# Where the inverse square roots of a Mamba-2 stage's two norms are taken: GpSimd powers or VectorE Newton steps

**Profile.** One profiled execution on the slowest core, in us unless ns is written; L12 is line 12 of the kernel. 1 busy time (PEld: TensorE's weight loads), 2 busy tenths in 40 slices (PEclk: granted clock), 3 DMA queues, 4 the chain that ended last, 5 costly groups with the idle time before them and its releaser, 6 DMA issues.

```text
span 3913.9 us, 63880 instructions
## 1 busy us (share of the span) xinstructions
PE 3368.3 (86%) x22787; PEld 2147.7 (55%) x22802; DVE 2962.4 (76%) x6366; ACT 1945.8 (50%) x4750; POOL 1136.4 (29%) x1183
## 2 busy tenths in 40 slices
PE   7799999999886296877989978788999999997765
PEld 3366666666554143664556655465666566664444
DVE  6798999989756867454367766768988888886668
ACT  4466666666552142431144434535666566663455
POOL 1633033215410200000011121113656565664110
PEclk9899999999997598988989998899999999998887
DMA  2222222222211010001000000112222222122000
GB/s 71 58 74 58 69 63 68 57 63 64 48 38 47 0 36 24 2 2 64 1 22 1 1 33 2 60 65 83 77 73 76 75 76 81 66 81 77 1 1 22
DMA packets 240232, 183.97 MB, mean 47 GB/s; under 512 B 117744, under 2 KB 216432, under 8 KB 239024
## 3 DMA queue, kind: packets, MB, share of 16 engines
q1 hardware_dynamic: 239920, 179.90, 15.2%
HBM read 164.61 MB, written 15.20 MB: 46 GB/s over the span
## 4 chain that ended last, share of the span: by engine, by line
PE 63%; DVE 26%; ACT 5%; issue 5%; SPq 0%; DMA 0%; POOL 0%; DVEq 0%; ACTq 0%; POOLq 0%
PE ps L310 22%; PE ps L3286 5%; PE ps L2912 3%; PE ps L3274 3%; PE ps L502 2%; PE ps L2958 2%; PE ps L580 1%; PE ps L2695 1%; DVE hMX L3031 1%; PE ps L3265 1%; PE ps L1972 1%; PE ps L2918 1%; PE ps L2171 1%; DVE daq L732 1%; PE ps L316 1%
## 5 line engine op out<-in xcount | busy, mean ns | idle before, releaser
L310 PE MATMUL ps<-xT,min 128*128 128x512 f32 (+1 forms) x1072 | 496.1, 608 | 11.8 <-DVE macc L3426 11.4
L3426 DVE SCALAR_TENSOR_TENSOR macc<-ps,mcw,macc 128x508 f32<-128x508 f32 (+2 forms) x408 | 302.6, 742 | 80.5 <-ACT macc L3353 70.8
L3527 POOL TENSOR_TENSOR mSQ<-mSQ,mtn 128x512 f32<-128x512 f32 x128 | 234.6, 1833 | 331.2 <-ACT mtn L3378 331.1
L310 PEld LDWEIGHTS ps<-xT,min 128*128 128x128 f32 (+1 forms) x1072 | 191.0, 189 | 228.2 <-issue 205.7
L3520 POOL TENSOR_TENSOR mE<-mE,mCB 128x1024 f32<-128x1024 f32 x128 | 302.2, 2361 | 44.4 <-DVE mE L3436 26.4
L3436 DVE TENSOR_TENSOR_SCAN mE<-mE,mid 128x1024 f32<-128x1024 f32 x128 | 300.1, 2344 | 0.0
L3031 DVE TENSOR_REDUCE hMX<-ps 128x2 f32<-128x512 f32 x256 | 165.4, 686 | 110.3 <-PE ps L2918 109.6
L3286 PE MATMUL ps<-mwo,macc 128*128 128x256 f32 x1024 | 243.0, 380 | 5.4 <-DVE macc L3443 5.3
L3374 ACT ACTIVATE mtn<-ps,mcol 128x64 f32<-128x64 f32 x1024 | 222.9, 334 | 2.8 <-PE ps L3265 2.8
L826 POOL TENSOR_TENSOR dTB<-did,dNB 128x1024 f32<-128x1024 f32 (+1 forms) x10 | 29.1, 2912 | 664.7 <-DMA dNB<-d_N 600.4
L2998 ACT ACTIVATE hE<-ps 128x512 f32<-128x512 f32 x256 | 139.0, 595 | 156.2 <-PE ps L2912 156.2
(11 more groups left out here) (597 smaller groups left out, 8261.2 us busy)
## 6 DMA issues: line engine op xcount, KB each, us to landing
mE<-m_decay SPq DMA_DIRECT2D x128, 512.0 KB, 3.5
dwk<-in_L_attn_Wk SPq DMA_DIRECT2D x64, 128.0 KB, 2.3
dwq<-in_L_attn_Wq SPq DMA_DIRECT2D x64, 128.0 KB, 2.3
dwv<-in_L_attn_Wv SPq DMA_DIRECT2D x64, 128.0 KB, 2.3
dwg<-in_L_attn_Wg SPq DMA_DIRECT2D x64, 128.0 KB, 2.4
dwo<-in_L_attn_Wo SPq DMA_DIRECT2D x64, 128.0 KB, 2.6
min<-in_m_in SPq DMA_DIRECT2D x2, 4096.0 KB, 18.2
d_N<-dNT SPq DMA_DIRECT2D x256, 16.0 KB, 1.5
```

What stands on the lines that cost most here:

```text
L310: t = pe.matmul(out, w[:, j, :], self.c.xT[:, j, blk(g, 512)], start=j == 0, stop=j == 1)
L3426: x = dve.scalar_tensor_tensor(out=acc[:, :, 3 - j:T], in0=p[:, :, 0:T - 3 + j], scalar=self.cw[:, i, j:j + 1], in1=acc[:, :, 3 - j:T], op ...
L3527: pool.tensor_tensor(self.SQ[g % 2][:, :], self.SQ[g % 2][:, :], self.tn[s][:, :], ALU.add).then_inc(*self.sqa.up)
```

**Old kernel.**

- median of 3 runs: 3909.68 us (3906.28 to 3915.85)
- the profiled execution, its time / its span: 3915.85 us / 3913.9 us
- busy, share of span: TensorE: 3368.3 us, 86%
- VectorE: 2962.4 us, 76%
- ScalarE: 1945.8 us, 50%
- GpSimd: 1136.4 us, 29%
- chain that ended last: PE 63%, DVE 26%, ACT 5%, issue 5%

**Reference program.**

```python
proj = hidden_states @ W_in.T
...
y = y.reshape(B_, L_, D_INNER)                       # D_INNER = 4096
g = y * jax.nn.silu(z)
gs = D_INNER // G                                    # G = 1
gr = g.reshape(B_, L_, G, gs)
var = jnp.mean(gr * gr, axis=-1, keepdims=True)
gn = (gr * lax.rsqrt(var + EPS)).reshape(B_, L_, D_INNER) * norm_w
return gn @ W_out.T
...
x = _layernorm(x + _L3_attn_ref(x, ...), axis=-1)    # (x - m) / sqrt(v + 1e-5)
```

**Patch.** Both inverse square roots of each group move from GpSimd, which takes them as a power of -0.5, to VectorE, which computes them with a shift, a linear step and three Newton iterations of three instructions each. The offset (minus mean times root) moves along. The four sums of a group, before spread over four steps of the order, are done in one step, and so are the four statistics. GpSimd keeps the masks and the sums of squares.

```diff
@@ -3171,8 +3171,7 @@
         self.dm, self.dtr = t("dt", 2), t("dt_turned", 2)
         self.abs_, self.e0, self.ln, self.rel = s("dt_abs", 2), s("dt_exp", 2), s("dt_ln", 2), s("dt_relu", 2)
         self.dtx, self.sc, self.cols = v("dt_sum", 2), s("decay", 2), s("dt_cols", 2)
-        self.aexp, self.won, self.summed, self.smv = s("a", 2), p("wo", 2), v("summed", 4), v("mean", 4)
-        self.root, self.var, self.off = p("root", 4), v("var", 4), p("offset", 4)
+        self.aexp, self.won, self.summed, self.smv, self.off = s("a", 2), p("wo", 2), v("summed", 4), v("mean", 4), v("offset", 4)
         self.zm, self.xm, self.cbm, self.tr, self.y, self.accd, self.sm = (
             t("z", 128), t("x", 136), t("cb", 4), t("turn", 128), t("y", 128), t("acc", 128), t("sum", 4))
         self.zt, self.ci, self.xs, self.xd, self.cb, self.sq = (
@@ -3186,11 +3185,9 @@
     def order(self):
 
         seq, units = self.seq, self.units_before
-        for t in range(len(seq) + 14):
+        for t in range(len(seq) + 13):
             for step, q in (("yd", t - 3), ("x2", t - 1), ("em", t - 1), ("z", t), ("sq", t - 3), ("x", t), ("close", t - 4), ("cb", t - 1),
-                            ("decay", t), ("rsq", t - 5),
-                            ("sum0", t - 7), ("sum1", t - 8), ("stat0", t - 8), ("sum2", t - 9), ("stat1", t - 9), ("sum3", t - 10),
-                            ("stat2", t - 10), ("stat3", t - 11), ("norm", t - 12), ("scale", t - 13),
+                            ("decay", t), ("rsq", t - 5), ("sums", t - 7), ("stats", t - 9), ("rsqrt", t - 11), ("scale", t - 12),
                             ("tr", t - 1), ("taps", t), ("acc", t - 3), ("y", t - 2)):
                 if not 0 <= q < len(seq):
                     continue
@@ -3200,7 +3197,7 @@
                 elif step == "cb":
                     if i == 33:
                         yield step, q, units[q], g, i
-                elif step in ("close", "rsq", "norm", "scale") or step[:-1] in ("sum", "stat"):
+                elif step in ("close", "rsq", "sums", "stats", "rsqrt", "scale"):
                     if i == 31:
                         yield step, q, units[q], g, i
                 elif i < 32:
@@ -3444,32 +3441,27 @@
             elif step == "close":
                 dve.wait_ge(*self.sm.at(g + 1))
                 dve.tensor_scalar(self.sw[:, 4:8], bank(6)[:, 0:4], 1.0 / 4096, 1e-5, ALU.mult, ALU.add).then_inc(*self.smv.up)
-            elif step[:-1] == "sum":
-                j, sw = int(step[3]), self.sw
-                if j == 0:
-                    if g:
-                        dve.wait_ge(*c.xn.at(4 * self.n + g))
-                    dve.wait_ge(*self.accd.at(u + 1))
-                    dve.wait_ge(*self.root.at(g + 1))
-                    kept = []
-                x = dve.scalar_tensor_tensor(out=c.R[:, j, :], in0=bank(to + j // 2)[:, blk(j % 2, 256)], scalar=sw[:, j:j + 1],
-                                             in1=c.X[:, 4 * g + j, :], op0=ALU.mult, op1=ALU.add)
-                if j < 3:
-                    kept.append(own(x))
-                else:
-                    x.then_inc(*self.summed.up)
-            elif step[:-1] == "stat":
-                j = int(step[4])
-                if j < 3:
-                    dve.wait_ge(own.sem, kept[j])
-                else:
-                    dve.wait_ge(*self.summed.at(g + 1))
-                o = own(dve.bn_stats(c.st[:, j, 0:6], c.R[:, j, :]))
-                if j == 3:
-                    dve.wait_ge(own.sem, o)
-                    for n in range(4):
-                        x = dve.bn_aggr(c.st[:, n, 6:8], c.st[:, n, 0:6])
-                    x.then_inc(*self.var.up)
+            elif step == "rsq":
+                dve.wait_ge(*self.smv.at(g + 1))
+                last = c.rsqrt_rest(dve, own, [self.sw[:, blk(n, 4)] for n in range(3)])
+            elif step == "sums":
+                sw = self.sw
+                if g:
+                    dve.wait_ge(*c.xn.at(4 * self.n + g))
+                dve.wait_ge(*self.accd.at(u + 1))
+                dve.wait_ge(own.sem, last)
+                for j in range(4):
+                    x = dve.scalar_tensor_tensor(out=c.R[:, j, :], in0=bank(to + j // 2)[:, blk(j % 2, 256)], scalar=sw[:, j:j + 1],
+                                                 in1=c.X[:, 4 * g + j, :], op0=ALU.mult, op1=ALU.add)
+                x.then_inc(*self.summed.up)
+            elif step == "stats":
+                dve.wait_ge(*self.summed.at(g + 1))
+                last = c.moments_of(dve, own, [(c.R[:, j, :], 0) for j in range(4)], c.st)
+            elif step == "rsqrt":
+                dve.wait_ge(own.sem, last)
+                dve.wait_ge(own.sem, c.rsqrt_of(dve, own, c.st, c.rsq, 1e-5))
+                dve.scalar_tensor_tensor(out=c.rsq[:, 12:16], in0=c.st[:, :, 6:7].rearrange("p a b -> p (a b)"), scalar=-1.0, in1=c.rsq[:, 0:4],
+                                         op0=ALU.mult, op1=ALU.mult).then_inc(*self.off.up)
 
     def gpsimd(self, pool, own):
         c = self.c
@@ -3484,9 +3476,6 @@
             w = scaled(i)
         w.then_inc(*self.won.up)
         self.before(pool)
-        rsq, flat = c.rsq, lambda k: c.st[:, :, k:k + 1].rearrange("p a b -> p (a b)")
-        ready = own(pool.memset(flat(8), -0.5))
-        pool.wait_ge(own.sem, ready)
         for step, q, u, g, i in self.order():
             s = q % 4
             if step == "cb":
@@ -3502,17 +3491,6 @@
                     w = scaled(i)
                 if q == 3:
                     w.then_inc(*self.won.up)
-            elif step == "rsq":
-                pool.wait_ge(*self.smv.at(g + 1))
-                pool.tensor_tensor(self.sw[:, 0:4], self.sw[:, 4:8], flat(8), ALU.pow).then_inc(*self.root.up)
-            elif step == "norm":
-                pool.wait_ge(*self.var.at(g + 1))
-                o = own(pool.tensor_scalar(rsq[:, 4:8], flat(7), 1e-5, 1.0, ALU.add, ALU.mult))
-                pool.tensor_scalar(rsq[:, 8:12], flat(6), -1.0, 1.0, ALU.mult, ALU.mult)
-                pool.wait_ge(own.sem, o)
-                o = own(pool.tensor_tensor(rsq[:, 0:4], rsq[:, 4:8], flat(8), ALU.pow))
-                pool.wait_ge(own.sem, o)
-                pool.tensor_tensor(rsq[:, 12:16], rsq[:, 8:12], rsq[:, 0:4], ALU.mult).then_inc(*self.off.up)
             elif step == "em":
                 pool.wait_ge(*self.de.at(u + 1))
                 pool.wait_ge(*self.cb.at(g + 1))
```

**Predicted.** TensorE was taken to set the pace, running without a gap. The first three groups' 0.3 us plus the last group's 2.1 us gave 2.4 us, or 3912.1 us, likely within 3905 to 3921 us.

**Outcome.** The kernel now needs 0.59% more time.

The changed kernel takes 3931.65 us in the median (3924.13 to 3939.19, four runs) against 3911.43 us (3906.28 to 3915.85, four runs). Over all 31 recorded runs of the changed kernel the median is 3934.51 us, and on these the ratio rests: 1.0059, with a 95% interval of 1.0047 to 1.0072, or 18 to 28 us more. Every ratio here is taken over fast runs alone, which leaves out one run of the kernel before at 4439.20 us and one with the bunching alone at 12043.93 us, both at a much lower granted clock. The prediction had 3912 us and a range up to 3921 us.

A forecast was written before the change was run, and what follows sets the result against it.

The forecast's parts named there:

- Nine dependent small instructions take 0.2 us each: Price read at 3907.0 to 3908.8 us, giving Newton chains on VectorE of 2.2 us (eleven instructions) and 2.6 us (thirteen).
- The first three groups hide nearly all; 0.3 us in all: In the first three groups the chains, two steps apart, hide behind TensorE; 0.1 us each allowed for the second root.
- The reckoning of the slack: Ahead of the taps, one insertion may last about 2.5 us before TensorE waits; each following step wins back about 0.7 us.
- The 0.7 us between scan and taps: Gap on VectorE from decay scan's end (2942.29) to the taps' start (2942.97), counted as part of the 2.5 us.
- The last group has nothing to hide behind, plus 2.1 us: At the last group, first chain plus 1.0, second plus 0.9, bunching plus 0.2 us; ScalarE's scaling starts 2.1 us later.
- Bunching changes little: Doing sums and statistics together (about 1.7 and 1.9 us) was put at plus 0.2 us, in the last group.
- The named way to a slower result: VectorE's lag passed on over four groups, 4.8 us of chain each, less 4 us: about 3927 us; slower given 0.08.

**Why the prediction was wrong.**

**The main cause.** VectorE's small `tensor_scalar` instructions on SBUF operands were held until the GpSimd instruction beside them ended. Two in each Newton chain took 1.2 and 2.3 us instead of 0.17, so the chains of 2.2 and 2.6 us became 5.3 and 5.7 us (2920.29 to 2925.54, and 2965.67 to 2971.33). That is more than VectorE may lag behind before TensorE runs out of work, and TensorE waited 2.9 to 3.3 us six times. Its wait for the taps grew from 11.4 to 29.9 us, 18.5 of the 23.9 us that the stage grew by in the two profiled executions. Two instructions of this kind placed alone show it. With two `tensor_scalar` and ten `tensor_reduce` added to the kernel before at these places it took 3933.80 us (1.0054, 1.0039 to 1.0069). With twelve `tensor_reduce` and no `tensor_scalar` it took 3911.83 us (0.9999, 0.9990 to 1.0009). In the first of these two kernels 12.7 us were added waits for the taps; the rest was their interruptions, a lower granted clock after two of them, and the last group.

The Trainium skill states the mechanism ("SBUF — State Buffer", section "Who interferes with whom"): VectorE and GpSimd share one pair of SBUF ports, a `tensor_scalar` can use both pairs, an instruction with two SBUF inputs needs the shared read port, and whoever starts first keeps the pair for its whole instruction. The traces agree with it for the sum of squares and the mask product: the held instructions ended within 0.03 us of GpSimd's, and reductions with their single input ran beside two GpSimd instructions at 0.16 us each. They do not show it for GpSimd's power of four numbers: a `tensor_scalar` that started 0.10 us into that instruction of 1.02 us took 0.17 us, and so it was in all four groups.

**"Nine dependent small instructions take 0.2 us each."** This price, used for the chains of the first three groups, is the step that failed. It was read at the kernel's end, where GpSimd is idle, and carried to a place where GpSimd is busy. In the changed kernel the same instructions took 0.17 us in the last group, where GpSimd was done. So the price was right for an idle GpSimd, and what GpSimd does beside the chains was not looked at.

Why GpSimd always runs at that place can be read in the timeline. The chain follows the decay scan, which has two SBUF inputs itself. GpSimd's sum of squares starts during the scan and ends 1.06 us after it (2920.37 to 2921.43); wherever it starts beside a scan in the changed kernel, 114 times, it ends 1.06 to 1.08 us after the scan, so it too is held. The mask product, for which the same scan had to be done, is next in GpSimd's queue and starts at 2921.40, ahead of VectorE's second instruction at 2921.50. It seems that a chain of dependent instructions lets the other engine in between its links; this is read from the order of the starts, and no run varied it.

**"The first three groups hide nearly all; 0.3 us in all."** The term measured 21.9 us (first projection matmul to the last closing, 958.9 to 980.8 us): 18.6 us in the six waits, 1.6 us because a wait splits a run of eight matmuls (3.70 us unbroken, 1.98 us for each four), and 1.7 us of a lower granted clock (0.54) after one of them. The reckoning of the slack itself, about 2.5 us, nearly held. A chain of 5.3 us ended in a wait of 3.28 us at the first place and one of 5.7 us in 2.90 us at the second, so 2.0 and 2.8 us were absorbed. With 2.2 us of reductions added to the kernel before at these places TensorE waited 2.3 us more in six places, and the whole kernel's time was unchanged within its interval. One detail was off. The 0.7 us between scan and taps were read in a step of the steady part, where a sum of 0.46 us fills part of them; at the first chain, just after the group's closing, for which VectorE waits 3 us, the taps follow the scan at once in the kernel before (2929.43 and 2929.35).

**"The last group has nothing to hide behind, plus 2.1 us."** Right, and in its parts too: from the closing to ScalarE's scaling it was 8.44 us against 6.47 before, plus 1.97 us. The first chain cost 1.1 us more than the power (1.0 forecast), the second 0.8 us more (0.9), and the rest 0.1 us (0.2).

**"Bunching changes little."** Right: alone it took 3911.67 us (1.0001, 0.9992 to 1.0011).

**The named way to a slower result**, that VectorE's lag is passed on, was priced at about 3927 us. Its own terms, four times 4.8 less 4 us, give 15.2 us and so 3925 us. That lies nearer to the measured time than the forecast, but by luck, as its mechanism was not the one at work. It counted the instructions at 0.2 us and denied the slack, but the slack exists, as the twelve reductions show, and the chains were more than twice as long as counted (5.3 and 5.7 us instead of 2.2 and 2.6).

**How much the place matters.** With both chains moved ahead of the scan, same instructions, the kernel took 3922.73 us (1.0025, 1.0015 to 1.0034). TensorE's wait fell to 17.0 us, and no `tensor_scalar` of the moved chains took more than 0.17 us. In each chain one instruction with two SBUF inputs was then held for 1 us by the sum of squares that starts there. So the place recovers a good half. In the profiled execution the stage is still 9.2 us longer than before: 5.6 us of TensorE's waits, 1.6 us of their interruptions and 2.0 us in the last group.

**What to carry to other kernels.**

Before work moves onto VectorE, look in the timeline at what GpSimd does at that very place. An instruction of four numbers can cost as much as the GpSimd instruction it meets (2.27 us instead of 0.17), and a dependent chain can meet one after the other. `tensor_scalar` on SBUF and instructions with two SBUF inputs were held here by large GpSimd instructions (1.3 to 2.4 us); reductions of one SBUF input (0.16 us) and the taps, with one input in PSUM (2.30 us for three beside the mask product, 2.29 without it), were not. Take an instruction's duration from a row with the same neighbours, and hold a chain's length against the lag that the bounding engine tolerates: 2.2 us of reductions cost TensorE 0.3 to 0.4 us, a chain of 5.3 us cost 3.3.

**What the runs showed of the hardware beyond the expected.**

- GpSimd's hold is complete and not a slowing: 0.17 us became 1.17 and 2.27 us, each ending with GpSimd's instruction. It goes the other way too: the sum of squares takes 1.27 us alone and 2.49 us when it starts beside the scan.
- Not every GpSimd instruction holds: beside the power of four numbers (1.02 us) a `tensor_scalar` took 0.17 us, four times of four.
- A wait costs more than its length: eight matmuls in one run took 3.70 us, the same eight split by a wait 1.98 us for each four.
- A wait of TensorE of about 3 us was followed by a lower clock only sometimes: of three waits of 3.28 us in the changed kernel, one was followed by 3.6 us at a granted clock of 0.54 (matmuls of 3.53 instead of 1.98 us), the other two by matmuls at full speed (1.98 us). With two `tensor_scalar` and ten reductions added to the kernel before, waits of 2.77 and 2.87 us were followed by a granted clock of 0.50, and one of 2.78 us by full clock.
